# The attention maximum pass with the second head of each pair moved to the upper half of TensorE's rows

## The edit

The slots of the second head (j = 1) read rows 64 to 127 of `qq` and `khl` in place of rows 0 to 63 of `qq` and `kh1`; the values are the same copies. The first slot of each pair of heads waits, besides, until all eight copies of that pair have landed. The slots are dealt out to the steps in twos and fours in place of threes, so that both heads' slots of one query tile and key half always stand side by side.

```diff
-MAX_FROM = (0, 3, 6, 9, 12, 15, 18, 21, 24, 28, 32)
+MAX_FROM = (0, 4, 8, 10, 14, 16, 20, 22, 26, 28, 32)
 MAX_STEPS = {3 + i: range(MAX_FROM[i], MAX_FROM[i + 1]) for i in range(10)}
...
                     if slot < 2:
                         pe.wait_ge(pj_free, n * 4 + 4)
                     else:
                         pe.wait_ge(mx_free, n * 32 + (slot - 1))
-                    pe.matmul(mxb[:, j, :], qq[0:DH, par, j, i * P:(i + 1) * P],
-                              kh1[0:DH, par, j, kk * HALF:(kk + 1) * HALF],
+                    if slot == 0:
+                        pe.wait_ge(hi_copied, n * 128 + 128)
+                    rows, keys = (slice(0, DH), kh1) if j == 0 else (slice(DH, P), khl)
+                    pe.matmul(mxb[:, j, :], qq[rows, par, j, i * P:(i + 1) * P],
+                              keys[rows, par, j, kk * HALF:(kk + 1) * HALF],
                               start=True, stop=True).then_inc(mx_done, 1)
```

## The computation

```python
qk = (x @ W_qk + b_qk).reshape(b, s, H, D_HEAD, 2)      # b 8, s 1024, H 8, D_HEAD 64
q, k = (qk[..., 0], qk[..., 1])
sim = jnp.einsum('bihd,bjhd->bhij', q, k) * scale
attn = jax.nn.softmax(sim, axis=-1)
o = jnp.einsum('bhij,bjhd->bihd', attn, v)
...
x = x + s * g                                            # s: attention branch, g: silu(experts)
```

## Where the time went without the edit

| | |
|---|---|
| median of 3 runs | 2312.94 us (2300.88, 2312.94, 2314.46) |
| span of the profiled execution | 2312.2 us, granted TensorE clock 0.955 |
| PE (TensorE matmul) busy, whole span | 2116.2 us (92%) |
| PE busy, 400 to 1900 us (attention) | 1450.16 of 1500 us, granted clock 0.99 |
| DVE (VectorE) busy, the same stretch | 1028.53 us |
| POOL (GpSimd) busy, the same stretch | 1000.72 us |
| ACT (ScalarE) busy, the same stretch | 656.70 us |

### One profiled run, no edit

One profiled execution on the slowest core, in us unless ns is written; L12 is line 12 of the kernel. 1 busy time (PEld: TensorE's weight loads), 2 busy tenths in 40 slices (PEclk: granted clock), 3 DMA queues, 4 the chain that ended last, 5 costly groups with the idle time before them and its releaser, 6 DMA issues. The chain is left out here.

```text
span 2312.2 us, 32953 instructions
## 1 busy us (share of the span) xinstructions
PE 2116.2 (92%) x8301; PEld 1083.1 (47%) x8302; DVE 1552.2 (67%) x2858; ACT 1004.2 (43%) x1544; POOL 1415.3 (61%) x827
## 2 busy tenths in 40 slices
PE   7599999998999899989998999899999998999970
PEld 6344445444444454445444444444444435777750
DVE  5766767666767676767775777677777634666649
ACT  4234444453354345434443444344434442555544
POOL 1267765775677467746774677467755681565553
PEclk9679999999999999999999999999999996999985
DMA  8121111111111111111111110111001002333336
GB/s 254 28 55 27 27 26 35 41 35 30 27 39 32 29 32 35 27 33 32 32 26 38 33 27 25 38 33 27 25 19 28 19 1 59 101 101 107 109 107 183
DMA packets 148021, 114.31 MB, mean 49 GB/s; under 512 B 14602, under 2 KB 125602, under 8 KB 147890
## 3 DMA queue, kind: packets, MB, share of 16 engines
q1 hardware_dynamic: 128560, 88.64, 14.9%
q0 software_dynamic: 8704, 17.91, 2.3%
q10 hardware_dynamic: 10628, 6.13, 0.9%
HBM read 47.77 MB, written 31.04 MB: 34 GB/s over the span
## 5 line engine op out<-in xcount | busy, mean ns | idle before, releaser
L682 POOL TENSOR_TENSOR psum<-psum,probs 128x1024 f32<-128x1024 f32 x384 | 912.5, 2376 | 312.1 <-ACT probs L720 305.4
L720 ACT ACTIVATE probs<-st 128x1024 f32<-128x1024 f32 x512 | 521.4, 1023 | 811.6 <-PE st L981 787.4
L772 DVE TENSOR_REDUCE mx<-mxb 128x1 f32<-128x512 f32 x1024 | 671.1, 687 | 252.0 <-PE mxb L916 248.8
L994 PE MATMUL ov<-probs,V 128*64 128x512 f32 x2048 | 556.6, 622 | 2.5 <-ACT probs L720 0.2
L980 PE MATMUL st<-qq,khl 128*128 128x512 f32 x1024 | 448.3, 438 | 0.5 <-DMA qlm<-mrow 0.5
L916 PE MATMUL mxb<-kh,qq 64*128 64x512 f32 x1024 | 415.6, 466 | 23.5 <-DVE khl L763 20.7
L981 PE MATMUL st<-qlm,kh 65*128 65x512 f32 x1024 | 408.4, 399 | 0.0
L916 PEld LDWEIGHTS mxb<-kh,qq 64*128 64x128 f32 x1024 | 168.4, 187 | 409.1 <-DVE mx L772 326.4
L682 POOL TENSOR_TENSOR psum<-probs 128x1024 f32<-128x1024 f32 x64 | 152.0, 2375 | 254.4 <-ACT probs L720 254.4
L980 PEld LDWEIGHTS st<-qq,khl 128*128 128x128 f32 x1024 | 194.3, 190 | 176.2 <-issue 122.1
L818 DVE RECIPROCAL rsum<-rsum 128x128 f32<-128x128 f32 x256 | 228.9, 921 | 33.8 <-ACT rsum L728 32.9
(11 more groups left out here) (183 smaller groups left out, 2127.1 us busy)
## 6 DMA issues: line engine op xcount, KB each, us to landing
qq<-qq SPq DMA_DIRECT2D x128, 128.0 KB, 2.2
khl<-kh SPq DMA_DIRECT2D x128, 128.0 KB, 2.2
xs<-slot_scratch SPq DMA_DIRECT2D x136, 64.5 KB, 1.8
xb<-xn_scratch SPq DMA_DIRECT2D x16, 512.0 KB, 5.2
r<-y_scratch SPq DMA_DIRECT2D x32, 256.0 KB, 3.2
xin<-in_L_attn_x SPq DMA_DIRECT2D x8, 512.0 KB, 5.6
xn_scratch<-xnorm ACTq DMA_DIRECT2D x8, 512.0 KB, 6.1
att_scratch<-y SPq DMA_DIRECT2D x8, 512.0 KB, 3.2
```

What stands on the lines that cost most here:

```text
L682: nc.gpsimd.tensor_tensor(psum8[:, u % 2, :], a0, probs[:, (8 * u + kt) % NP, :], ALU.add).then_inc(acc_done, 1)
L720: nc.scalar.activation(probs[:, s % NP, :], st[:, s % 2, :, :], ACT.Exp, scale=SCALE).then_inc(exp_done, 1)
L772: nc.vector.tensor_reduce(mx[:, j, i, kk:kk + 1], mxb[:, j, :], AX.X, ALU.max).then_inc(mx_free, 1)
L994: last = pe.matmul(ov[DH * j:DH * j + DH, :], V[:, kt, c0:c0 + DH], probs[:, s % NP, j * HALF:(j + 1) * HALF], start=(kt == 0), stop=(kt = ...
```

## A guess before measuring

TensorE was taken to bound the kernel: slots -1.7 us and wait +1.3 us make -0.4 us a pair, some -12 us over 31 pairs, 2301 us, leaned to 2298 us. Range: 2250 to 2345 us, 8 times in 10.

## Measured

Change in run time: +0.85%.

The changed kernel takes 2329.52 us (median of 7 runs, 2320.06 to 2333.90), the kernel before, run beside it, 2312.81 us. The ratio is 1.0085, 95% interval 1.0065 to 1.0105: the change costs about 20 us.

The account below looks back on a forecast made before the run.

Parts of the forecast that it names:

- TensorE bounds the stage: Between 400 and 1900 us TensorE is busy for 1450 of 1500 us, so its work and waits go straight into the end.
- The halves overlap: Ahead of the multiplication by V, ten groups of two slots take about 0.45 us each, 4.5 us in all.
- A two behind the multiplication by V can't overlap: Six such groups need the second reduction for their second slot; each holds TensorE about 0.85 us, 5.4 us in all.
- The slots cost 1.7 us less a pair: All slots of a pair of heads on TensorE: 9.9 us after the change against 11.6 us before.
- The wait costs 1.3 us a pair: Ahead of the first slot: the last copy lands at 523.03, slots began at 521.70, so 1.3 us more idle TensorE.
- I lean a little lower: Final adjustment of the whole time: the idle time lets VectorE catch up, so 2298 us in place of 2301 us.
- The way to the slower side: Row halves don't overlap in the slots: 0.9 us a pair more, about 2340 us; slower by over 1% got chance 0.22.

## Review

### Why the prediction was wrong

The main cause of the measured outcome is the wait for the copies: it costs TensorE 45 us of idle time (65.7 in place of 20.7 us), and the granted clock halves around 14 of the 32 idle stretches, another 25 us (35 us if the attention stage is taken by itself). With the wait moved one step later, nothing else but the first four slots' rows changed, the kernel took 2263.73 us beside 2303.24 us before. The overlap and the new dealing gain about 49 us, the wait takes about 69 with what it does to the clock.

Point by point:

- *TensorE bounds the stage.* Right. Its idle time and its clock went straight into the end.
- *The halves overlap, and a two, a group of two slots, falls from 0.66 to 0.45 us.* Right: both matmuls start within 10 ns and a two holds 0.43 us.
- *A two behind the multiplication by V can't overlap and holds 0.85 us, since its second slot needs VectorE's second reduction.* Right: 0.87 us.
- *The slots cost 1.7 us less a pair, some 53 us over 31 pairs.* Near, and in part by luck. The prediction counted ten twos and twelve singles a pair before; the steps have twelve twos and eight singles (ten twos ahead of the multiplication by V, two behind it), 11.3 us by its own prices and not 11.6. After, ten twos of 0.43 us and six of 0.86 us make 9.5 us and not 9.9, so the two errors cancel. The dealing alone measured 16 us, the overlap on top of it 26 us in 28 of the 32 slots; with the first two, which works at once only in the changed kernel (an estimate of 0.23 us over 31 pairs, 7 us), that makes 49 us.
- *The wait costs 1.3 us a pair, 40 us.* Right: 45 us more idle time, and with the wait alone added to the kernel before, three of the four pairs that saw no more half clock took 1.3 to 1.4 us longer, the fourth 1.1. Between the kernel with the wait moved and the one with the wait filled by five extra matmuls lie 36 us, and the moved one gives up 7 us of overlap, which makes 43 us for the wait, with 19 us more at half clock in it (227 against 208.5).
- *"I lean a little lower, since the idle time lets VectorE catch up."* Here it failed. The sum had no term for what 2 us of idleness do to TensorE's clock. The trace of before had the warning: it ran at half clock for 3.4 or 6.8 us around the 4.5 to 4.8 us gaps at each turn of the loop, five times, as these rows show with 1.98 us where the multiplication by V took 1.08:

```profile
572.35 0.49 PE L902 MATMUL mxb<-xt_hi,wqk_hi 128*128 128x512 f32 x1 [4.54 <-issue]
...
573.48 1.98 PE L994 MATMUL ov<-probs,V 128*64 128x512 f32 x4
```

  The changed kernel has its 2 us gap 32 times, 14 of them with a fall, and 97 us more at half clock. With the gap filled by work that nobody needs, the kernel took 2301.10 us beside 2303.24 us and was 25 us faster than the changed one. In place of a lean of -3 us there stood +25. Nor did VectorE catch up in a way that showed: TensorE waited 3.3 us for its reductions of the slots, against 2.9 us before. What such a gap of 2 us does could not be read from these five longer ones; that the sum put it at nothing was the error.
- *The way to the slower side: the halves don't overlap, 2340 us.* The kernel came out slower, within 11 us of that figure, and for another reason. Without the overlap it would have been far worse: with both heads on the lower rows, and all else as changed, it took 2657.02 us (2583.19 to 2657.70), as the clock then stayed at half for up to tens of microseconds after a wait.

The account: -16 (dealing) -33 (overlap) +43 (wait) +25 (clock) = +19 us; measured +20 us. Each term is in the main the difference between two neighbours in a chain of four kernels, so the sum has to come out and is no test. What supports the terms apart from it are the 45 us of idle time and the 35 us that the changed kernel's pairs with more half clock took longer than the same pairs with the wait filled.

The time lay within the range of 2250 to 2345 us, and the forecast of 2298 us had the wrong sign. What stays open is what exactly makes the clock come back. The runs show that it comes back within 3 to 10 us with both halves of the rows at work, and with one half mostly after 41 to 68 us in the dealing of before and 14 to 38 us in the new one. With wait and dealing the same, the rows alone made this difference; why they do is open.

### What to carry to other kernels

Before a new wait is put ahead of the engine that bounds the kernel, look where else the awaited thing is still early enough: here one step later it cost nothing, and the change that lost 20 us gained 42. Price an idle stretch of a bounding TensorE in two parts, its length and the stretch at half clock that may follow, and look in the trace of before for what its shortest gaps did to the granted clock. When two half-height matmuls have different data, put them on different halves of the rows, and make sure that both are released at the same time.

### What the runs showed of the hardware

- Idle stretches of 0.5 to 0.7 us ahead of the slots lowered no clock in the kernel before; stretches of about 2 us did in 14 of 32 cases in the changed kernel and in 27 of 32 with the wait alone added to the kernel before. In the changed kernel the clock then went from 2.4 to 1.2 GHz, between 1.2 us before and 1.9 us after the end of the gap.
- A TensorE that is busy all the time can stay at half clock: with the wait alone added to the kernel before, it was busy for 60.00 of 60.00 us at a granted clock of 0.50, on a mixture with many matmuls on one half of the rows. The Trainium skill, page "TensorE: Matmul & The Clock Gate", section "Part 1: The HAM clock gate (the "warmup" mystery)", says that by default the array is throttled and activity releases it; this stretch shows that being busy by the profile isn't always enough.
- A wait that cost about 69 us in the changed kernel, clock included, cost 531 us when it was added to the kernel before (2834.49 beside 2303.24 us), with nearly the same idle time (65.7 and 65.6 us). The price of a gap depends on what runs behind it.
- With the changed kernel's wait filled, 79 us less at half clock were worth 25 us; within the attention stage 96 us less were worth 35 us, 0.37 us each. In the long stretches with the wait alone added to the kernel before, a microsecond at half clock cost 0.44 us.
